# A first step with its own instruction order in the slot attention of a two-layer decoder

## The edit

The first step gets a list of its own on each engine, and its old special cases inside the common list go. ScalarE computes one exponential of a constant ahead of the low-rank copies. GpSimd splits the value and gate weights ahead of its sine products, once the last normalization is done. VectorE picks the slot weights before the layer norm's statistics, and has the reciprocals (`invert_sum`) behind the rotations (`times_cosine`, `add_sine`). TensorE has the third projection between the slot scores and the transposes of the exponentials, and the fourth whole. The functions that are called are the same.

```diff
 gpsimd, step
+                        if is_first(p, c):
+                            pool.wait_ge(norm.xn_ready, 4 * B)
+                            split_low(S_VG)
...
                             times_sine(0)
-                            if c == 0:
+                            if c == 0 and not is_first(p, c):
                                 split_low(S_VG)
 scalar
                     act.wait_ge(gain_done, 1)
+                    act.activation(exp_table[:, :], one_rows[0:STACK, :], ACT.Exp)
...
                         if is_first(p, c):
+                            swap_halves(0)
+                            swap_halves(1)
                             norm.scalar(act, 1, 1)
+                            exp_slots()
+                            swap_halves(2)
+                            copy_es()
+                            swap_halves(3)
+                            copy_low_rank(1)
+                            for b in range(HB):
+                                copy_vg(b)
+                            return
 vector
+                    dve.wait_ge(ws2_done, 1)
+                    pick_weights(0)
                     norm.vector_stats(dve, 3, 1)
                     norm.vector_apply(dve, 3, 1)
...
                     low_rank_low(0)
-                    dve.wait_ge(ws2_done, 1)
-                    pick_weights(0)
...
+                        if is_first(p, c):
+                            times_cosine(0)
+                            clip()
+                            times_cosine(1)
+                            norm.vector_low(dve, 1, 1)
+                            low_es()
+                            add_sine(0)
+                            times_cosine(2)
+                            add_sine(1)
+                            times_cosine(3)
+                            low_rank_low(1)
+                            add_sine(2)
+                            add_sine(3)
+                            silu(0)
+                            invert_sum(0)
+                            silu(1)
+                            causal_scores(0)
+                            invert_sum(1)
+                            silu(2)
+                            causal_scores(1)
+                            silu(3)
+                            return
 tensor
                             project_qk(0)
                             project_qk(1)
                             norm.tensor(pe, 3, 1)
+                            slot_scores()
+                            project_qk(2)
+                            turn_slots()
+                            project_qk(3)
+                            slot_rank(1)
+                            running_sum()
+                            for b in range(3):
+                                project_vg(b)
+                            scores(0)
+                            scores(1)
+                            project_vg(3)
+                            return
```

More of the change, by code:

```diff
@@ L1113, in slot_attention @@
             s1_f = sb("s1_f", [STACK, HN])
+            exp_table = sb("exp_table", [STACK, 1])
             s1T = sb("s1T", [STACK, N], F32R)
@@ L1373, in step @@
                         if proj:
-                            if c == 0 and not is_first(p, c):
+                            if c == 0:
                                 split_high(S_VG)
@@ L1377, in step @@
                                 split_high(S_QK0, 1)
-                            if is_first(p, c):
-                                copy_low_rank(1)
                             swap_halves(2)
@@ L1399, in _, with pick_weights @@
                 def _(dve):
+                    def pick_weights(pair):
+                        dve.tensor_copy(ws2_pair[:, :], ws2[:, bass.ds(pair * 128, 128)]).then_inc(picked, 1)
+                    dve.wait_ge(ws2_done, 1)
+                    pick_weights(0)
                     norm.vector_stats(dve, 3, 1)
@@ L1408, in _ @@
                     low_rank_low(0)
-                    def pick_weights(pair):
-                        dve.tensor_copy(ws2_pair[:, :], ws2[:, bass.ds(pair * 128, 128)]).then_inc(picked, 1)
-                    dve.wait_ge(ws2_done, 1)
-                    pick_weights(0)
                     def step(p, c, proj, attn, tail, more):
@@ L1518, in step @@
                             scale_and_gate(1)
-                        if is_first(p, c):
-                            norm.vector_low(dve, 1, 1)
                         if proj:
@@ L1523, in step @@
                             times_cosine(0)
[L1524 to L1529, removed]
                         if proj:
@@ L1532, in step @@
                             invert_sum(1)
-                        if proj and not is_first(p, c):
+                        if proj:
                             times_cosine(1)
@@ L1736, in step @@
                             into_slots()
-                        if proj and not is_first(p, c):
+                        if proj:
                             project_qk(0)
-                        if proj:
                             turn_slots()
-                        if proj and not is_first(p, c):
                             project_qk(1)
@@ L1746, in step @@
                             project_qk(2)
-                        if is_first(p, c):
-                            slot_rank(1)
                         if tail:
```

## The computation

```python
q = _rope((hs @ Wq.T).reshape(B, T, H, DK), cos, sin); k = _rope(...)   # rotated
v = (hs @ Wv.T) ...;  g = (hs @ Wg.T) ...
s = jnp.clip(hs @ Ws1.T @ Ws2.T + bs2, -CLAMP, CLAMP)     # low rank: 16
z = jax.lax.cumlogsumexp(s, axis=2)
es, enz = jnp.exp(s), jnp.exp(-z)
A = jnp.where(mask, jnp.einsum('bhtd,bhjd->bhtj', q, k) * scale, 0.0)
ok = enz * jnp.einsum('bhtj,bhjm->bhtm', A, es)
qv = jax.nn.softmax(ok, axis=-1)
W2 = jnp.where(mask, jnp.einsum('bhtm,bhjm->bhtj', qv * enz, es), 0.0)
o = jnp.einsum('bhtj,bhjd->bhtd', W2, v)                  # then norm, silu gate, @ Wo.T
```

## Baseline

| | before |
|---|---|
| median of 3 runs | 898.41 us (897.57 to 899.76) |
| the profiled execution's own time | 900.42 us |
| span in its trace | 898.6 us |
| TensorE busy (PE) | 822.8 us, 92% |
| VectorE busy (DVE) | 701.8 us, 78% |
| ScalarE busy (ACT) | 579.7 us, 65% |
| GpSimd busy (POOL) | 504.2 us, 56% |
| granted TensorE clock, mean | 0.979 |

### One profiled run, no edit

How to read it: one execution, slowest core, us unless ns; L and a number is a source line. 1 busy time by engine, 2 the same in 40 slices (tenths; PEclk the granted TensorE clock), 3 DMA queues, 4 the chain that set the end, 5 groups by cost and what they waited for, 6 DMA issues and landing times. The chain is left out here.

```text
span 898.6 us, 17031 instructions
## 1 busy us (share of the span) xinstructions
PE 822.8 (92%) x5691; PEld 696.4 (77%) x5694; DVE 701.8 (78%) x1140; ACT 579.7 (65%) x1400; POOL 504.2 (56%) x441
## 2 busy tenths in 40 slices
PE   5799999999999867789999999999999998788798
PEld 4688888888888746677888888888888887666587
DVE  6767867867877788688888888888988885799633
ACT  5566566566566465557776777677777774776432
POOL 4576576576585100347666667676777765485000
PEclk9899999999999989899999999999999998899999
DMA  9210110110100000101001010101010000300001
GB/s 299 89 48 1 47 47 0 47 47 0 47 13 1 1 1 1 58 1 39 22 0 58 0 58 0 58 0 58 0 58 0 13 1 1 104 1 2 1 1 47
DMA packets 9272, 28.56 MB, mean 32 GB/s; under 512 B 1520, under 2 KB 6192, under 8 KB 7056
## 3 DMA queue, kind: packets, MB, share of 16 engines
q1 hardware_dynamic: 9232, 28.04, 8.9%
HBM read 26.98 MB, written 1.05 MB: 31 GB/s over the span
## 5 line engine op out<-in xcount | busy, mean ns | idle before, releaser
L156 PE MATMUL bank_pair<-xT_hi,a_w_hi 128*128 128x512 f32 x256 | 111.5, 435 | 1.5 <-DVE xT_lo L147 1.5
L156 PE MATMUL bank_pair<-xT_lo,a_w_hi 128*128 128x512 f32 x256 | 102.7, 401 | 0.0
L156 PE MATMUL bank_pair<-xT_hi,a_w_lo 128*128 128x512 f32 x256 | 102.6, 401 | 0.0
L156 PE MATMUL bank_pair<-a_w_hi,xT_hi 128*128 128x256 f32 (+1 forms) x256 | 92.2, 360 | 5.6 <-POOL a_w_lo L1209 3.6
L1228 POOL TENSOR_TENSOR a_swapped<-a_swapped,rope 128x512 f32<-128x512 f32 x64 | 88.4, 1401 | 10.3 <-ACT a_swapped L1302 10.3
L456 POOL TENSOR_TENSOR a_swapped<-a_swapped,rope 128x512 f32<-128x512 f32 x32 | 49.9, 1560 | 67.3 <-ACT a_swapped L564 67.3
L156 PE MATMUL bank_pair<-a_w_hi,xT_lo 128*128 128x256 f32 (+1 forms) x256 | 86.2, 337 | 0.0
L156 PE MATMUL bank_pair<-a_w_lo,xT_hi 128*128 128x256 f32 (+1 forms) x256 | 86.1, 336 | 0.0
L117 POOL TENSOR_TENSOR ln_rstd<-ln_var_eps,ln_power 128x4 f32<-128x4 f32 x12 | 13.6, 1132 | 94.7 <-DVE ln_var_eps L111 94.6
L563 ACT ACTIVATE a_swapped<-bank_pair 32x512 f32<-32x512 f32 x32 | 18.9, 591 | 67.5 <-PE bank_pair L156 61.1
L533 ACT ACTIVATE og<-bank_pair,a_nmax 128x128 f32<-128x128 f32 x128 | 45.1, 378 | 24.2 <-DVE a_nmax L624 24.2
(11 more groups left out here) (283 smaller groups left out, 2657.9 us busy)
## 6 DMA issues: line engine op xcount, KB each, us to landing
slot_w_raw<-in_w SPq DMA_DIRECT2D x8, 1280.0 KB, 5.4
a_w_raw<-in_w SPq DMA_DIRECT2D x7, 1024.0 KB, 4.7
x_ffn_w<-in_ffn_w SPq DMA_DIRECT2D x2, 1024.0 KB, 9.4
x<-in_x SPq DMA_DIRECT2D x2, 512.0 KB, 5.5
a_w_raw<-in_w SPq DMA_DIRECT2D x2, 512.0 KB, 7.2
ctx<-in_ctx SPq DMA_DIRECT2D x1, 1024.0 KB, 16.5
out<-x SPq DMA_DIRECT2D x4, 256.0 KB, 2.6
f_gate_f<-in_ffn_gate SPq DMA_DIRECT2D x1, 704.0 KB, 4.3
```

Of the source, the lines that this page charges most:

```text
L156: last = pe.matmul(out, w, x, start=(kts[0] == 0 and i == 0), stop=(kts[-1] == KT - 1 and i == len(passes) - 1))
```

## Forecast, written ahead of the run

TensorE, the busiest engine, runs in order and waits in the first step: 2.14 + 2.57 + 1.8 = 6.5 us saved, less 2.4 given back, nets 4.1 us; forecast 894.3 us, range 892.0 to 896.8.

## On the chip

Run time stayed within half a per cent, down by 0.34%.

The changed kernel takes 895.56 us (median of 20 runs, 892.94 to 898.05), against 898.61 us before (20 runs, 896.17 to 900.98): 3.05 us less, a ratio of 0.9966 with a 95% interval of 0.9957 to 0.9976. The profiled execution took 896.24 us.

The account below looks back on a forecast made before the run.

Parts of the forecast that it names:

- TensorE's waits for the exponentials and before the scores, and the scores at half clock: First step, TensorE: waits of 2.14 and 2.57 us and 1.8 us of slow scores saved, 6.5 us in all.
- Two waits of VectorE for GpSimd: First step: low part of the slots and two sine additions beside GpSimd's rotations give back 2 x 1.2 = 2.4 us.
- some risk of half clock: End of the first step: TensorE idles for the late reciprocals, perhaps slowing the 1.89 us products into the slots; no price.
- The net of 4.1 us: Gain left of the 6.5 us earlier start of the products into the slots, after 2.4 us given back.
- The forecast's path to a slower kernel: GpSimd's weight split precedes VectorE's low-rank subtraction, slot scores held over 2 us, half clock, about 901 us; slower 0.05.
- its full 1.28 us: First step: the exponential's table load, counted as 1.28 us of TensorE's 2.14 us wait, to be loaded while ScalarE is idle.
- The 2.57 us behind the reciprocals: TensorE's wait before the first step's query-key scores, rotations behind 3.36 us of reciprocals on VectorE; counted as saved, 2.57 us.
- the later steps only shift: Steps after the first were to shift with the earlier start of the products into the slots.

## Afterwards

### Why the prediction was right in direction and range, and where its sum was not

The main cause, as the runs show it: in the first step TensorE waits 0.30 us for the exponentials instead of 2.14, since their table is loaded ahead and a projection stands in front of their transposes, and it no longer runs at half clock behind this wait and behind the 2.57 us wait before the scores, as it did in both traces of the kernel before (granted clock 1.00 over 356.10 to 377.14 us in the changed kernel). The scores start 6.1 us sooner after the stage's first product, and the second step's products into the slots 5.1 and 5.3 us sooner in two pairs of traces. The 2.57 us wait itself is mostly not saved. TensorE waits 1.74 + 0.38 us at the end of the step instead, for the late reciprocals and what follows them on VectorE, with half clock behind it, so that the second step's running sum is only 2.1 and 3.6 us sooner in the two pairs. The medians differ by 3.05 us, between the two. The table load moved ahead alone, in the kernel before, already took the median to 895.50 us, at a ratio of 0.9974 (0.9952 to 0.9996).

Point by point:

- Forecast were 894.3 us, 892.0 to 896.8, with 0.72 for faster by over 0.3%. Measured were 895.56 us and a ratio of 0.9966 (0.9957 to 0.9976): inside the range, and at the edge of the 0.3%.
- TensorE's waits for the exponentials and before the scores, and the scores at half clock, were to be worth 6.5 us. At these three places it went nearly as said: 0.30 us of the first wait was left, none of the second, and the scores took 1.95 us, against an estimate of 1.8. What the sum missed is that in the kernel before the projections behind the first wait ran at half clock too (granted clock 0.54 over 365.51 to 369.20 us). In a trace of the kernel before with the reciprocals alone moved, which kept 1.00 behind the same wait, the first step's running sum came 1.59 us sooner. So the scores' start moved by 6.1 us, where the two waits alone make 4.7.
- Two waits of VectorE for GpSimd were to give 2.4 us back. It was 1.6: the first sine addition took 1.78 us and the second 1.17, against 0.69 undisturbed, and the low part of the slots 0.77. The mechanism was right: the two additions ended 0.55 and 0.54 us after the GpSimd product that was running when they began (until 367.67 and 369.37 us). The Trainium skill ("SBUF — State Buffer", section "Who interferes with whom") states that a VectorE instruction with two SBUF inputs contends with a GpSimd instruction that reads SBUF; the trace agrees in these two additions.
- The step that failed: TensorE's idle time at the end of the step was seen, with "some risk of half clock", and that half clock got no price. The net of 4.1 us then stood for the start of the products into the slots. That start moved by more, 5.1 us, but from it to the running sum the second step took 10.21 and 8.89 us in two traces, against 7.21 before: the unpriced clock took 3.0 and 1.7 us. In a trace with seven unused products put into that wait, the granted clock stayed at 1.00, the products took 2.00 us instead of 3.67, and the running sum came 2.84 us sooner. The half clock missed before and the half clock missed after partly cancelled, so that the total fits is in part luck.
- What the half clock at the end of the step costs in the whole time is not settled. By the two traces of the changed kernel, the one with that wait filled should take 892.7 or 894.1 us. It took 895.25 us, and its interval (0.9941 to 0.9981, or 893.3 to 896.9 us) holds the second figure and not the first.
- The forecast's path to a slower kernel, GpSimd's weight split getting ahead of VectorE's low-rank subtraction, did not come about: the subtraction began first, by 0.04 us (360.51 against 360.55 us), and took 0.68 us, as before. In the other three traces with this order it was ahead by 0.05 us.
- The table load was told of as part of the first wait, with its full 1.28 us. Moving it alone took only 0.69 us off that wait (2.14 to 1.45), because the first part of the load had run beside the clip that the exponential waits for. The Trainium skill ("ScalarE: Activation LUTs", section "What ACT_TABLE_LOAD costs") counts about 2.66 us for a switch of tables, 1.38 of them a drain. The trace differs in the drain: the load took 1.28 us, and from the end of the copy before it (363.51 us) to the start of the exponential (364.82) only 1.31 us passed.
- The 2.57 us behind the reciprocals were counted as saved in full. Moved behind the rotations alone, the reciprocals gave nothing: 899.75 us, a ratio of 1.0007 (0.9991 to 1.0024). The change with the reciprocals put back in front of the last two sine additions took 893.88 us (0.9956, 0.9933 to 0.9979). Compared without any fall of the clock, in one trace each, their place is worth 0.46 us (the second step's running sum at 29.73 us in the stage, against 29.27 in the changed kernel with its last wait filled), and the rest of the new order, beyond the table load, 1.32 us (31.05 against 29.73). The parts of that rest, the moved projection, GpSimd's weight split and VectorE's pick of the slot weights, were not run alone. So the gain comes from the table load and the order of the other work, and from the falls of the clock that change with it. How much of the 3.05 us each of these brings is open, since the clock differed from trace to trace and, with the table load alone, from run to run (0.975 to 0.988 on the mean, at 900.16 and 892.76 us).
- That the later steps only shift held: from the second step's running sum to the last one it took 341.25 us before and 341.30 after.

### What to carry to other kernels

A wait that is moved in an in-order engine has to be priced where it goes: VectorE's 3.4 us of reciprocals were due in this step wherever they stood, and a late place turned a wait in the middle of the step into one at its end. Write the price of TensorE's half clock beside every wait that a new order leaves, since here it was 1.7 and 3.0 us behind a wait of 2.1, and check with filler products whether it is paid. For a few us in a kernel whose earlier parts vary by 6, count from the start of the stage in the trace, take more than one trace, compare the clock of the traced run with that of the other runs, and only then read the medians.

### What the hardware showed

The granted clock did not follow from the length of a wait. It fell to half behind waits of 2.14 and 2.57 us in two traces of the kernel before, and behind 1.74 + 0.38 us in two of the changed one, but stayed at 1.00 behind 2.14 us in the kernel with the reciprocals alone moved, behind 1.45 and 2.57 us with the table load alone, and behind 2.89 us with the reciprocals put back. A single trace does not tell whether a given wait costs it. One kernel, the one before with the table load alone moved, had runs with a mean granted clock from 0.975 (900.16 us) to 0.988 (892.76 us).
